# Attention scores from two fp32r pieces in 64 rows instead of three bf16 pieces in 96

### What does this kernel compute?

```python
def cross_attn(x, ctx, qw, kw, vw, ow, ob):
    q = linear(x, qw).reshape(Bq, Nq, H, DH)        # H = 16, DH = 16
    k = linear(ctx, kw).reshape(Bq, Nk, H, DH)
    v = linear(ctx, vw).reshape(Bq, Nk, H, DH)
    sim = jnp.einsum('bihd,bjhd->bhij', q, k) * DH ** (-0.5)
    attn = jax.nn.softmax(sim, axis=-1)
    out = jnp.einsum('bhij,bjhd->bihd', attn, v).reshape(Bq, Nq, D)
    return linear(out, ow, ob)
x = cross_attn(layernorm(x, ln1_g, ln1_b), layernorm(x, ln1_g, ln1_b), q1_w, ...) + x
x = cross_attn(layernorm(x, ln2_g, ln2_b), context, q2_w, ...) + x
x = geglu_ff(layernorm(x, ln3_g, ln3_b), ff1_w, ...) + x
```

### What was edited?

Queries and keys are split into two fp32r pieces, high and low. A head's stack has three blocks of 16 rows (the high and low parts crossed) and two rows for its maximum, 50 rows in all; two heads share the 128 partitions, one from row 0 and one from row 64. The score matmuls take the heads so that the row halves mostly alternate. The value matmuls of a key tile stand after the second score matmul of the next tile, not after the fourth. GpSimd writes the rows of ones and clears the rows of the maxima, in place of a load; eight buffers hold the split context keys, which are stored tile by tile.

```diff
-MROW = 96
-NSTK = MROW + 2 * G
-QSPLIT, KSPLIT = (0, 0, 1, 1, 0, 2), (0, 1, 0, 1, 2, 0)
+HROW = 64
+MROW = 32
+NSTK = 50
+PR = G // 2
...
-        ks = [place(f"ks{p}", [P, G, NKP], BF16, R2 + 13312 * p) for p in range(2)]
+        ks = [place(f"ks{p}", [P, PR, NKP], F32R, R2 + 13312 * p) for p in range(2)]
...
-        qs = [place(f"qs{p}", [P, G, NQ], BF16, R4 + 4096 * p) for p in range(2)]
+        qs = [place(f"qs{p}", [P, PR, NQ], F32R, R4 + 4096 * p) for p in range(2)]
...
-        stg = [place(f"stg{i}", [P, 3, NQ], BF16, cn_at + 3072 * i if i < 3 else R4 + 8192 + 13312) for i in range(4)]
-        stk = place("stk", [P, 3, 1602], BF16, cn_at)
+        stg = [place(f"stg{i}", [P, 2, NQ], F32R, pt_at + 4096 * i) for i in range(4)]
+        stk = [place(f"stk{n}", [P, 2, CHK[0][1]], F32R, cn_at + 3232 * n if n < 3 else pt_at + 3232 * (n - 3))
+               for n in range(8)]
...
                     for k0, kn in pieces:
-                        for r in range(6):
-                            sp.dma_start(ks[unit % 2][span(16 * r, 16), :, span(k0, kn)],
-                                         scr[k][KSPLIT[r]].rearrange("(g h d) n -> g d h n", h=G, d=DH1)[g][:, :, span(k0, kn)]) \
+                        for z in range(2):
+                            src = heads_of(halves_of[k], g, z)[:, :, :, span(k0, kn)]
+                            for row, piece in ((0, 0), (DH1, 1), (MROW + 2, 0)):
+                                sp.dma_start(ks[unit % 2][span(HROW * z + row, DH1), :, span(k0, kn)].bitcast(F32), src[piece]) \
...
+                    if unit >= 2:
+                        then_batch(pool.drain())
+                        pool.memset(qs[p][span(MROW, 2), :, :].bitcast(F32), 0.0)
+                        then_batch(pool.memset(qs[p][span(HROW + MROW, 2), :, :].bitcast(F32), 0.0))
+                        pool.sem_inc(s["m_clear"], 1)
...
-                    cross, p, i, q, c = unit >= NG, unit % 2, n // QT % G, n % QT, n // (G * QT)
+                    cross, p, c = unit >= NG, unit % 2, n // (G * QT)
+                    j, q, z = n // (2 * QT) % PR, n // 2 % QT, n % 2
+                    rows = span(HROW * z, NSTK)
...
-                    pe.matmul(bank(4 + n % 4, kn), qs[p][0:MROW, i, span(P * q, P)], ks[p][0:MROW, i, span(k0, kn)],
+                    pe.matmul(bank(4 + n % 4, kn), qs[p][rows, j, span(P * q, P)], ks[p][rows, j, span(k0, kn)],
...
-                            pe.matmul(bank(score_bank(unit, n)), ks[p][0:NSTK, i, span(P * k, P)], qs[p][0:NSTK, i, :],
+                            j, rows = (i ^ 1) // 2, span(HROW * ((i ^ 1) % 2), NSTK)
+                            pe.matmul(bank(score_bank(unit, n)), ks[p][rows, j, span(P * k, P)], qs[p][rows, j, :],
...
-                        if k:
-                            values1(unit, k - 1, done, tiles)
+                            if k and i == 1:
+                                values1(unit, k - 1, done, tiles)
...
-                def thirds(tiles, dst, width):
...
+                def highs(tiles, dst, width):
+
+                    for n in tiles:
+                        sc.wait_ge(s["pj_done"], b * 14 + n + 1)
+                        sc.activation(dst(n, 0), ps[:, n % 4, 0:width(n)], ACT.Copy).then_inc(s["hi_done"], 1)
...
-                def rests(tiles, dst, width):
...
+                def lows(tiles, dst, width):
+
+                    for n in tiles:
+                        dve.wait_ge(s["hi_done"], b * 14 + n + 1)
+                        dve.tensor_tensor(dst(n, 1), ps[:, n % 4, 0:width(n)], dst(n, 0).bitcast(F32), ALU.subtract) \
+                           .then_inc(s["lo_done"], 1)
```

More of the change, by code:

```diff
@@ L44 @@
 MC0 = 402
-MC1 = -(-NK // 4)
-CH1 = [((MC1 - 1) * c, MC1) for c in range(4)]
+MC1 = 402
+CH1 = [(min(400 * c, NK - MC1), MC1) for c in range(4)]
 CHK = [(0, 402), (402, 400), (802, 400), (1202, 400)]
-MROW = 96
-NSTK = MROW + 2 * G
-QSPLIT, KSPLIT = (0, 0, 1, 1, 0, 2), (0, 1, 0, 1, 2, 0)
+HROW = 64
+MROW = 32
+NSTK = 50
+PR = G // 2
 MASKED = -1e30
@@ L59 @@
 E_BATCH1 = NG * G * (QT + KT)
-POOL_BATCH = 5
+SP_BATCH = 16 * (4 + 8 + 2)
+POOL_BATCH = 5 + 6 + 12
 DVE_HEAD, DVE_BATCH = 4, 93
@@ L141, in program @@
         m3 = place("m3", [P, QT, 3], BF16)
-        m2 = place("m2", [P, QT, G, 2], BF16)
+        m2 = place("m2", [P, QT, PR, HROW + MROW + 2], BF16)
         acc, rec = (place(n, [P, NQ], F32, xn_at + o) for n, o in (("acc", 0), ("rec", 2048)))
@@ L181, in program @@
         ps = ctx.enter_context(nc.psum_tensor("ps", [P, 8, 512], F32))
+        halves_of = {n: nc.dram_tensor(f"halves_{n}", (2, D, m), F32, kind="Internal").ap()
+                     for n, m in (("q", NQ), ("k", NQ), ("qx", NQ), ("kx", NK + 1))}
         names = """settled su_evac su_mm consts_loaded w_loaded a_stored0 a_stored1 su_loaded0 su_loaded1
@@ L187, in program @@
             w_full w_free m_ready qk_done exp_done pv_done u_done b_added
-            keys_ready heads_loaded p_split sum_mm rec_done b_moved ut_done o0_done dve_head dve_step
-            xn_ready xnt_mm xnt_ready pj_done s1_done s2_done r_done s3_done sp_stored stack_loaded0 stack_loaded1 stack_more0 stack_more1
+            keys_ready m_clear p_split sum_mm rec_done b_moved ut_done o0_done dve_head dve_step
+            xn_ready xnt_mm xnt_ready pj_done hi_done lo_done sp_stored stack_loaded0 stack_loaded1 stack_more0 stack_more1
             v_mm v_evac w1_full w1_free m1_ready qk1_done exp1_done m1_rows pv1_done vg_ready o1_free ao_done
@@ L213, in key_tile @@
         def key_tile(n, r):
-            return stk[:, r, span(*CHK[n % 4])]
+            return stk[n - 4][:, r, 0:CHK[n % 4][1]]
         def key_width(n):
@@ L314, in _, with heads_of @@
                 sp.wait_ge(s["o0_done"], b + 1)
-                for p in range(2):
-                    sp.dma_start(ks[p][MROW:NSTK, :, :], t["head_rows"].bitcast(BF16)).then_inc(s["heads_loaded"], 16)
+                def heads_of(src, g, z):
+                    return src.rearrange("s (g j z d) n -> g z s d j n", j=PR, z=2, d=DH1)[g, z]
                 def stack_q(g, unit, q):
-                    for r in range(6):
-                        sp.dma_start(qs[unit % 2][span(16 * r, 16), :, :],
-                                     scr[q][QSPLIT[r]].rearrange("(g h d) n -> g d h n", h=G, d=DH1)[g]) \
-                          .then_inc(s[f"stack_loaded{unit % 2}"], 16)
+                    for z in range(2):
+                        src = heads_of(halves_of[q], g, z)
+                        for row, piece in ((0, 0), (DH1, 0), (MROW + 2, 1)):
+                            sp.dma_start(qs[unit % 2][span(HROW * z + row, DH1), :, :].bitcast(F32), src[piece]) \
+                              .then_inc(s[f"stack_loaded{unit % 2}"], 16)
                 def stack_k(g, unit, k, pieces):
@@ L329, in stack_k @@
                     for k0, kn in pieces:
-                        for r in range(6):
-                            sp.dma_start(ks[unit % 2][span(16 * r, 16), :, span(k0, kn)],
-                                         scr[k][KSPLIT[r]].rearrange("(g h d) n -> g d h n", h=G, d=DH1)[g][:, :, span(k0, kn)]) \
-                              .then_inc(s[f"stack_loaded{unit % 2}" if k0 == 0 else f"stack_more{unit % 2}"], 16)
-                own, halves = [(0, NQ)], [(0, CH1[2][0] + 1), (CH1[2][0] + 1, NK - CH1[2][0] - 1)]
+                        for z in range(2):
+                            src = heads_of(halves_of[k], g, z)[:, :, :, span(k0, kn)]
+                            for row, piece in ((0, 0), (DH1, 1), (MROW + 2, 0)):
+                                sp.dma_start(ks[unit % 2][span(HROW * z + row, DH1), :, span(k0, kn)].bitcast(F32), src[piece]) \
+                                  .then_inc(s[f"stack_loaded{unit % 2}" if k0 == 0 else f"stack_more{unit % 2}"], 16)
@@ L337, in _, with store_halves @@
+                own, halves = [(0, NQ)], [(0, CH1[2][0] + 2), (CH1[2][0] + 2, NK - CH1[2][0] - 2)]
+                def store_halves(src, name, i, k0, kn, done):
+                    sp.wait_ge(s["lo_done"], b * 14 + done)
+                    sp.dma_start(halves_of[name][:, span(P * i, P), span(k0, kn)].rearrange("s p n -> p s n"), src.bitcast(F32)) \
+                      .then_inc(s["sp_stored"], 16)
                 for i in range(4):
-                    sp.wait_ge(s["s3_done"], b * 14 + i + 1)
@@ L339, in _ @@
-                    sp.dma_start(scr["q" if i < 2 else "k"][:, P * (i % 2):P * (i % 2) + P, :]
-                                 .rearrange("s p n -> p s n"), stg[i][:]).then_inc(s["sp_stored"], 16)
-                sp.wait_ge(s["sp_stored"], b * 128 + 64 + 16)
+                    store_halves(stg[i][:], "q" if i < 2 else "k", i % 2, 0, NQ, i + 1)
+                sp.wait_ge(s["sp_stored"], b * SP_BATCH + 64 + 16)
                 settle(sp)
                 for i in range(2):
-                    sp.wait_ge(s["s3_done"], b * 14 + 4 * i + 8)
```

(64 more changed lines are left out.)

### What did one profiled run look like?

One profiled execution on the slowest core, in us unless ns is written; L12 is line 12 of the kernel. 1 busy time (PEld: TensorE's weight loads), 2 busy tenths in 40 slices (PEclk: granted clock), 3 DMA queues, 4 the chain that ended last, 5 costly groups with the idle time before them and its releaser, 6 DMA issues.

```text
span 3326.7 us, 41727 instructions
## 1 busy us (share of the span) xinstructions
PE 2882.8 (87%) x12388; PEld 1712.0 (51%) x12388; DVE 2270.0 (68%) x3919; ACT 1215.4 (37%) x2228; POOL 359.4 (11%) x252
## 2 busy tenths in 40 slices
PE   4799997789799998778889999768979999977987
PEld 3677762222477775222257777322337777622224
DVE  3798857686378874668638885668835888566862
ACT  0233324256223332416513333333642333242561
POOL 3895000100000000020000000002000000001000
PEclk7899997689889998768989999777988999977898
DMA  7000003311000002223010000321201000033210
GB/s 235 13 3 6 0 3 87 64 36 21 24 13 6 3 1 62 44 48 55 1 33 7 6 0 1 73 56 31 49 1 33 7 6 0 3 87 64 35 21 26
DMA packets 89636, 105.26 MB, mean 32 GB/s; under 512 B 13862, under 2 KB 78187, under 8 KB 89136
## 3 DMA queue, kind: packets, MB, share of 16 engines
q1 hardware_dynamic: 88944, 102.52, 13.3%
q0 software_dynamic: 512, 0.53, 0.1%
HBM read 79.00 MB, written 23.47 MB: 31 GB/s over the span
## 4 chain that ended last, share of the span: by engine, by line
PE 59%; DVE 19%; issue 11%; SPq 4%; DMA 3%; ACT 2%; DVEq 0%; POOL 0%; ACTq 0%; POOLq 0%
DVE nmp L1133 8%; PE ps L816 4%; PE ps L582 3%; PE ps L583 3%; PE ps L611 3%; PE ps L568 3%; PE ps L614 3%; PE ps L615 3%; PE ps L599 3%; PE ps L613 3%; PE ps L612 3%; PE ps L602 3%; PE ps L601 3%; PE ps L603 3%; PE ps L600 3%
## 5 line engine op out<-in xcount | busy, mean ns | idle before, releaser
L896 ACT ACTIVATE pt<-ps 128x512 f32<-128x512 f32 x1088 | 564.7, 605 | 322.3 <-PE ps L754 321.6
L1133 DVE TENSOR_REDUCE nmp<-ps 128x1 f32<-128x401 f32 x1024 | 508.6, 566 | 106.8 <-PE ps L724 104.1
L724 PE MATMUL ps<-ks,qs 96*128 96x401 bf16 (+1 forms) x1280 | 458.3, 415 | 122.2 <-DMA qs<-scr_q 71.0
L840 ACT ACTIVATE pt<-ps 128x512 f32<-128x512 f32 x416 | 248.6, 598 | 854.8 <-PE ps L603 795.2
L754 PE MATMUL ps<-qs,ks 104*128 104x512 bf16 x1088 | 403.2, 418 | 31.2 <-DVE qs L1142 21.8
L1017 DVE TENSOR_TENSOR acc<-acc,pt 128x512 f32<-128x512 f32 x384 | 275.1, 716 | 211.1 <-ACT ph L841 201.9
L773 PE MATMUL ps<-pt,vg 128*32 128x512 f32 x2176 | 319.6, 654 | 42.8 <-DVE on L1150 38.2
L724 PEld LDWEIGHTS ps<-ks,qs 96*128 96x128 bf16 x1280 | 132.0, 105 | 368.2 <-DVE nmp L1133 134.8
L1019 DVE TENSOR_TENSOR pl<-pt,ph 128x512 fp32r<-128x512 f32 x416 | 301.2, 724 | 0.0
L754 PEld LDWEIGHTS ps<-qs,ks 104*128 104x128 bf16 x1088 | 104.1, 102 | 372.2 <-ACT pt L896 208.6
L990 DVE TENSOR_REDUCE nmp<-ps 128x1 f32<-128x402 f32 x512 | 271.2, 567 | 9.2 <-PE ps L583 4.5
(11 more groups left out here) (209 smaller groups left out, 4257.2 us busy)
## 6 DMA issues: line engine op xcount, KB each, us to landing
scr_kx<-stk SPq DMA_DIRECT2D x8, 1201.5 KB, 5.1
ks<-scr_kx SPq DMA_DIRECT2D x96, 100.1 KB, 3.4
ks<-scr_kx SPq DMA_DIRECT2D x96, 100.0 KB, 5.1
abuf<-scr_a SPq DMA_DIRECT2D x34, 256.0 KB, 2.6
ks<-scr_k SPq DMA_DIRECT2D x96, 64.0 KB, 3.1
qs<-scr_q SPq DMA_DIRECT2D x96, 64.0 KB, 2.9
qs<-scr_qx SPq DMA_DIRECT2D x96, 64.0 KB, 2.9
cn<-in_ctx SPq DMA_DIRECT2D x5, 1152.0 KB
```

Of the source, the lines that this page charges most:

```text
L724: pe.matmul(bank(4 + n % 4, kn), qs[p][0:MROW, i, span(P * q, P)], ks[p][0:MROW, i, span(k0, kn)], start=True, stop=True).then_inc(s["w1_f ...
L896: sc.activation(pt[:, n % 8, :], ps[:, score_bank(unit, n), :], ACT.Exp, scale=DH1 ** -0.5) \
L1133: dve.tensor_reduce(dst, ps[:, 4 + n % 4, 0:m], AX.X, ALU.max, negate=True) \
```

### How long did it take before?

| | before |
|---|---|
| median of 3 | 3319.51 us (3319.46 to 3328.98) |
| profiled execution | 3328.48 us, span 3326.7 us |
| TensorE busy | 2882.8 us, 87% |
| VectorE busy | 2270.0 us, 68% |
| ScalarE busy | 1215.4 us, 37% |
| GpSimd busy | 359.4 us, 11% |
| mean granted TensorE clock | 0.885 of full |
| score maxima, cross (VectorE, L1133) | 1024 of 566 ns, 508.6 us |
| first scores, 96 rows (L724) | 1280 of 415 ns, 458.3 us |
| second scores, 104 rows (L754) | 1088 of 418 ns, 403.2 us |
| values (L773) | 2176 of 654 ns, 319.6 us |
| exponentials (ScalarE, L896) | 1088 of 605 ns, 564.7 us |

### What happened to the run time?

Slower: a run takes 4.8% more time than it did.

The changed kernel takes 3482.38 us (3479.22 to 3489.91, four runs) against 3324.24 us for the kernel before: 158 us more, ratio 1.0475, interval 1.0456 to 1.0494.

What follows compares the result with a forecast made beforehand. VectorE's maxima were taken to bound steady cross-attention groups, with gains expected in the load waits ahead of groups. Savings of 4, 5, 4 and 3 us made 16 us a batch, 64 us over four: 3,255 us, range 3,190 to 3,330.

Steps and rivals of the forecast that it cites:

- VectorE's maxima set the pace in the steady part of a cross group: Steady part of a cross-attention group: 401-column maxima back to back, 0.503 us each, 64 a group, 32.2 us, whatever the score format.
- the placement in the groups with maxima: Cross-attention groups: values placed earlier bring little, since the maxima set the pace; no time given.
- its sum: Per batch: 4 us splitting and first load, 5 us self waits, 4 us cross waits, 3 us clock; 16 us.
- The step that failed most: After the self- and cross-attention load waits: TensorE no longer falls to its low clock, saving 3 us a batch.
- The slower outcome that the prediction allowed for: Key tiles: half-height or 128-row switches cost TensorE 0.7 us in 11 tiles of 12 groups, 92 us; slower has chance 0.22.
- The splitting and the first load: Ahead of the attention groups: fewer split pieces, eight key buffers and faster stack loads save 4 us a batch.
- The waits for loads: Before self- and cross-attention groups: stack loads in half as many, twice as long pieces save 5 and 4 us a batch.
- The self term: Self-attention: three waits for stack loads shrink, saving 5 us a batch.

### Why was the prediction wrong?

The main cause of the 158 us: in the attention groups TensorE stays at its low clock. With scores of 50 rows in alternating halves it stays there longer at the start of a group. With the value matmuls between the second and third score matmul as well, it stays there through nearly the whole last cross group, which has no maxima beside it. With the values moved back behind the fourth score matmul, and nothing else changed, the kernel took 3410 us. With every score matmul over 114 rows as well (which gives the sum of two heads' scores and not each head's) it took 3347 us: together 135 us less than the changed kernel's 3482 us. On the old full-height stacks the early values alone cost only 27 us; there the clock came back. A second cause is 35 us: GpSimd's writes of constant rows beside the layer norms. With those writes moved behind the norms alone the kernel took 3448 us. The two sum to 170 us, more than the loss; stages that the change shortened, such as splitting and first load, go the other way, and no kernel with both put right was run.

- That VectorE's maxima set the pace in the steady part of a cross group was right (0.503 us each before, 0.515 us after). There the early values even helped: with them moved back, a key tile (128 keys of a group) takes 3.20 us at full clock against 3.05. But the prediction judged the placement in the groups with maxima and gave it no term in its sum, and that was wrong. In the last group, without maxima, the kernel before was bound by exponentials at 1.97 us a key tile. The values in the middle make a loop of values, scores and exponentials, in which TensorE and ScalarE wait for each other; on the old stacks it takes 2.56 us a tile at full clock and costs 27 us over the kernel, on the new ones 3.83 us at half clock.
- The step that failed most is the clock: 3 us a batch were to be gained from TensorE no longer falling to its low clock. The reverse happened. The mean granted clock went from 0.885 to 0.84. Half-height scores left it at 0.50 for over 16 us at the start of the first cross group, where full-height ones had it back after 8 us (values after the fourth score in both). Doubling the second scores of the last group, more work, made the kernel 43 us faster.
- The slower outcome that the prediction allowed for was a cost of 0.7 us a tile for switching between half and full height, 3,350 us. The kernel went past that time, and by another mechanism: two halves start together (see below), and at full clock a key tile of a middle group takes 3.05 us, close to VectorE's pace. Nor did the trace before single out height: in the same key projection two full-height matmuls, too, start 0.28 us apart (1308.93 and 1309.21).
- The splitting and the first load were to give 4 us a batch: it was 5.2 us in the second batch, right.
- The waits for loads were to give 5 us in self and 4 us in cross attention. The self term counted three waits. In the second batch's chain the first, before the first maxima, belongs to the first load and went from 3.37 to 2.06 us; the other two shrank only from 2.27 and 2.18 us to 2.12 and 2.07, so that term was sized too large: 5 us against some 0.3. In the cross attention one of the two waits, of 4.02 us, left the chain and the other went from 4.48 to 3.73 us, about as forecast; yet the first three cross groups took 7.2 us longer. All this is small beside the clock.
- The writes of GpSimd were not in the sum at all. They lengthened the two layer norms behind the first block by 8.9 us in the second batch.

The Trainium skill, "TensorE: Matmul & The Clock Gate", section "What's actually happening", says that a monitor sets the clock by how busy TensorE has been. The run with the second scores of the last groups doubled agrees: the clock rose from 0.50 to 1.00. In the first cross group with half-height scores the profile counts TensorE busy 4.00 us of 4.00 and the clock was 0.50, so busy time as the profile counts it does not tell there, and the measurement decides.

What stays open: whether the clock follows the rows in use, the overlap of two halves, or something that goes with them. The full-height run had neither half height nor overlap. With the two heads of one half in a row and then those of the other, the overlap was rarer but not gone; the clock stayed low longer and the kernel took 3480 us instead of 3410, which speaks against the overlap. The early values on full-height fp32r scores were not run either. A kernel with full-height scores and the saved splitting, but with the constant rows written later, was not run.

### What carries over to other kernels?

Matmuls of half height, two at a time, can cost more through the clock than their overlap saves; before giving up height, look at the granted clock of the stretches concerned, above all where TensorE and another engine wait for each other. Place a dependent matmul so that the other engine has work queued while it runs, and check the order in the group with the least work beside it, not in the fullest one. A write moved to GpSimd need not be free: look at what VectorE has on the path meanwhile.

### What did the runs show of the hardware?

Two score matmuls in different halves can start at the same time. The changed kernel's timeline at full clock:

```profile
1655.43 0.50 PE L778 MATMUL ps<-qs,ks 50*128 50x512 f32 x1
1655.43 0.45 PE L748 MATMUL ps<-ks,qs 50*128 50x402 f32 x1
```

The Trainium skill, "TensorE: Matmul & The Clock Gate", section "The mechanism" of its part on packing small matmuls, says that tiles in different row groups overlap; the trace agrees.

More matmuls can be faster: 3439 us with the second scores of the last group of each attention doubled, 3482 us without.

In the layer norms of the changed kernel, a TENSOR_SCALAR of VectorE from SBUF to SBUF that begins beside a GpSimd memset ends about when the memset ends: one of 128x4 took 2.69 us, to 1317.44, beside a memset of 2x3202 to 1317.41; alone it takes 0.17 us. A TENSOR_TENSOR of 128x4 beside a memset at 1318.61 kept its 0.16 us.
